# A four-layer attention and expert network on one core: order of the first statistics, place of the ternary layer, and batches of the returned rows

## The diff under test

It has three parts. First, `x` comes in by two DMAs, and VectorE takes the statistics of batch 0 of layer 0 ahead of `dve_prepare_keys` and `dve_prepare_values`. Second, in the layer-2 attention the round -4 is gone: the experts' rows are added and their statistics taken in the round in which they are applied, before the output of batch i-2 instead of behind it; GpSimd gathers one tile behind the statistics and one behind `pre`, with two tiles instead of four gathered ahead; `ln2_b` is added to all of `x` once by GpSimd, at the end of the self-attention. Third, the ternary layer runs five rounds behind inside the layer-3 attention, with the tokens as output rows, so that it needs no transposes and its bias is a second matmul.

```diff
@@ PreNorm.dve_stats
+                if self.more is not None:
                     tiles = x[:, 2 * b:2 * b + 2, :]
...
@@ XAttn.rounds
-                for i in range(-3 if self.ahead is None else -4, B + 4):
+                for i in range(-3, B + (4 if self.behind is None else 5)):
...
@@ XAttn.pe
                                 wait(p, ln_x_done, self.ln.r0 + i - 2)
+                                if self.behind is not None:
+                                    wait(p, self.behind.s.x_done, i - 5)
...
                     if has(2):
                         p.wait_ge(s.oT_done, self.m0 + P * b + P)
+                    if self.behind is not None and has(5):
+                        self.behind.pe(p, i - 5)
+                    if has(2):
                         for k in range(2):
...
@@ XAttn.dve
+                    if i == -3 and not self.first_before_keys:
+                        self.dve_prepare_keys(v)
+                    if has(-3) and self.ahead is not None:
+                        self.ahead.dve_stats(v, i + 3)
+                    if i == -3 and not self.first_before_keys:
+                        self.dve_prepare_values(v)
                     if has(2):
                         v.wait_ge(s.y_done, self.n0 + b + 1)
...
                         self.ln.dve_stats(v, b, u)
+                    if self.behind is not None:
+                        if i == -3:
+                            self.behind.dve_prepare(v)
+                        if has(5):
+                            self.behind.dve(v, i - 5)
                     if has(-3):
                         if self.ahead is not None:
                             self.ahead.dve_apply(v, i + 3)
                         self.pre.dve_stats(v, i + 3)
-                    if self.ahead is not None:
-                        if i == -4:
-                            self.dve_prepare_keys(v)
-                        if has(-4):
-                            self.ahead.dve_stats(v, i + 4)
-                        if i == -4:
-                            self.dve_prepare_values(v)
+                        if i == -3 and self.first_before_keys:
+                            self.dve_prepare_keys(v)
+                            self.dve_prepare_values(v)
@@ XAttn.pool
+                    if has(-3) and self.ahead is not None:
+                        self.ahead.pool_rstd(g, i + 3)
                     if has(2):
                         self.ln.pool_rstd(g, i - 2, u)
                         self.ln.pool_shift(g, i - 2, u)
                     if has(-3):
                         self.pre.pool_rstd(g, i + 3)
-                    if has(-4) and self.ahead is not None:
-                        self.ahead.pool_rstd(g, i + 4)
+                        if self.ahead is not None:
+                            self.ahead.pool_next(g, i + 3)
@@ ReturnNorm
                 self.stats_at[b] = marked(ins)
+                v.wait_ge(chain, self.stats_at[b])
+                for k in range(2):
+                    ins = v.scalar_tensor_tensor(return_xs[:, k, :], res[:, 2 * b + k, :], inner_mv[:, 2 * b + k, 0:1], K("ln2_g"),
+                                                 ALU.subtract, ALU.mult)
+                self.weighed_at = marked(ins)
...
-                if 2 * b + 4 < NT:
-                    self.x.pool_back(g, 2 * b + 4, 2 * b + 6)
+                self.x.pool_back(g, 2 * b + 2, min(2 * b + 3, NT))
+
+            def pool_next(self, g, b):
+                self.x.pool_back(g, 2 * b + 3, min(2 * b + 4, NT))
+
+            def pool_biased(self, g):
+
+                g.wait_ge(ln_x_done, self.residual.r0 + B)
+                g.wait_ge(ln_saved, self.residual.k0 + B)
+                g.tensor_tensor(x[:, :, :], x[:, :, :], K("ln2_b").unsqueeze(1).to_broadcast([128, NT, D]), ALU.add).then_inc(self.biased, 1)
 
             def dve_apply(self, v, b):
                 v.wait_ge(self.rstd_done, 2 * b + 2)
...
                 for k in range(2):
-                    ins = v.scalar_tensor_tensor(return_xs[:, k, :], res[:, 2 * b + k, :], inner_mv[:, 2 * b + k, 0:1],
-                                                 inner_rstd[:, 2 * b + k:2 * b + k + 1].to_broadcast([128, D]), ALU.subtract, ALU.mult)
+                    tile = x[:, 2 * b + k, :]
+                    ins = v.scalar_tensor_tensor(tile, return_xs[:, k, :], inner_rstd[:, 2 * b + k:2 * b + k + 1], tile, ALU.mult, ALU.add)
                 linked(v, ins)
-                w, c = (K(n).unsqueeze(1).to_broadcast([128, 2, D]) for n in ("ln2_g", "ln2_b"))
-                linked(v, v.tensor_tensor(return_xs, return_xs, w, ALU.mult))
-                linked(v, v.tensor_tensor(return_xs, return_xs, c, ALU.add))
-                tiles = x[:, 2 * b:2 * b + 2, :]
-                linked(v, v.tensor_tensor(tiles, tiles, return_xs, ALU.add))
@@ Ternary
+            def bank(self, b):
+                return ps[:, 7, 0:256] if b < B - 3 else ps[:, b % 2, 0:256]
+
+            def pe(self, p, b):
+                s, bank = self.s, self.bank(b)
+                if b == 0:
+                    p.wait_ge(s.w_done, 1)
+                p.wait_ge(ln_xT_done, self.before.t0 + b + 1)
+                wait(p, s.x_done, b)
+                for k in range(2):
+                    out = bank[:, 128 * k:128 * k + 128]
+                    p.matmul(out, xnT[:, TQ * b + 128 * k:TQ * b + 128 * k + 128], wq3[:, :], start=True, stop=False)
+                    ins = p.matmul(out, ones_row, K("b3_row"), start=False, stop=True)
+                ins.then_inc(s.o_raw, 1)
+
+            def dve(self, v, b):
+                s = self.s
+                v.wait_ge(s.o_raw, b + 1)
+                tiles = x[:, 2 * b:2 * b + 2, :]
+                v.tensor_tensor(tiles, tiles, self.bank(b).rearrange("p (a d) -> p a d", a=2), ALU.add).then_inc(s.x_done, 1)
@@ the engines' programs
-        pre0 = PreNorm(0, after=[(in_x, 16)])
+        pre0 = PreNorm(0, landed=[(in_x, 16)] + [(in_rest, 32)] * (B - 1))
...
-            sp.dma_start(x[:, :, :], t["x"]).then_inc(in_x, 16)
+            sp.dma_start(x[:, 0:2, :], t["x"][:, 0:2, :]).then_inc(in_x, 16)
+            sp.dma_start(x[:, 2:NT, :], t["x"][:, 2:NT, :]).then_inc(in_rest, 16)
...
@@ gpsimd
             selfa.pool(g)
+            a2.ahead.pool_biased(g)
             x1.pool(g)
             a2.pool_prepare(g)
-            x1.pool_back(g, 0, 4)
+            x1.pool_back(g, 0, 2)
             a2.pool(g)
```

More of the change, by code:

```diff
@@ L105, in packs @@
     cols.add("alpha", 1)
-    cols.add("b3", 1)
     cols.add("rows01_ones", TQ)
-    for n in ("bv2", "bo2", "fmb_row", "fcb"):
+    for n in ("bv2", "bo2", "fmb_row", "fcb", "b3_row"):
         cols.add(n, D)
@@ L304, in __init__ @@
                 self.o_raw = sem("tern_o_raw")
-                self.o_done = sem("tern_o_done")
-                self.t_done = sem("tern_t_done")
                 self.x_done = sem("tern_x_done")
@@ L493, in build, with __init__ @@
         class XAttn:
-            def __init__(self, layer, order, pre, ln, pe_after=(), sync_after=None, pool_after=(), ahead=None, keys_after=(), act_after=()):
+            def __init__(self, layer, order, pre, ln, pe_after=(), sync_after=None, pool_after=(), ahead=None, keys_after=(), act_after=(), behind=None):
                 self.pe_after, self.pool_after, self.ahead = pe_after, pool_after, ahead
+                self.behind = behind
+                self.first_before_keys = layer == 0
                 self.keys_after, self.act_after = keys_after or pe_after, act_after
@@ L1583, in build, with __init__ @@
         class ReturnNorm:
-            def __init__(self, experts):
-                self.x, self.rstd_done = experts, sem("return_rstd_done")
+            def __init__(self, experts, residual):
+                self.x, self.residual = experts, residual
+                self.rstd_done, self.biased = sem("return_rstd_done"), sem("return_biased")
                 self.stats_at = {}
@@ L1605, in pool_rstd @@
                 g.tensor_tensor(tiles, tiles, K("minus_half"), ALU.pow).then_inc(self.rstd_done, 1)
-                if 2 * b + 4 < NT:
-                    self.x.pool_back(g, 2 * b + 4, 2 * b + 6)
+                self.x.pool_back(g, 2 * b + 2, min(2 * b + 3, NT))
[5 more added lines that the diff above has]
+                g.tensor_tensor(x[:, :, :], x[:, :, :], K("ln2_b").unsqueeze(1).to_broadcast([128, NT, D]), ALU.add).then_inc(self.biased, 1)
             def dve_apply(self, v, b):
                 v.wait_ge(self.rstd_done, 2 * b + 2)
+                v.wait_ge(chain, self.weighed_at)
+                if b == 0:
+                    v.wait_ge(self.biased, 1)
                 for k in range(2):
-                    ins = v.scalar_tensor_tensor(return_xs[:, k, :], res[:, 2 * b + k, :], inner_mv[:, 2 * b + k, 0:1],
-                                                 inner_rstd[:, 2 * b + k:2 * b + k + 1].to_broadcast([128, D]), ALU.subtract, ALU.mult)
+                    tile = x[:, 2 * b + k, :]
```

(38 more changed lines are left out.)

## The program it belongs to

```python
x = x + _L0_xattn_ref(_layernorm(x), ctx, ctx, ...)
x = x + _L0_ffn_ref(_layernorm(x), ...)
x = x + _L1_xattn_ref(_layernorm(x), ctx, ctx, mask, ...)
x = x + _L1_ffn_ref(_layernorm(x), ...)      # ends with _layernorm(out1 + acc, ln2_g, ln2_b)
x = x + _L2_xattn_ref(_layernorm(x), ctx, ...)
x = x + _L2_ffn_ref(_layernorm(x), ...)
x = x + _L3_xattn_ref(ctx, ctx, _layernorm(x), ...)
x = x + _L3_ffn_ref(_layernorm(x), L3_ffn_weight, L3_ffn_alpha, L3_ffn_bias)

def _L3_ffn_ref(input, weight, alpha, bias):
    delta = 0.7 * jnp.mean(jnp.abs(weight))
    w_eff = jnp.where(weight > delta, 1.0, jnp.where(weight < -delta, -1.0, 0.0)) * alpha
    return jnp.einsum('bsd,od->bso', input, w_eff) + bias
```

## Baseline

| what | value |
|---|---|
| profiled execution: its own time, its span | 1182.38 us, 1180.6 us |
| TensorE granted clock, mean | 0.864 of full |
| busy TensorE, VectorE, ScalarE, GpSimd | 872.2, 675.8, 505.8, 531.7 us |
| shares of the chain that ended last: PE, DVE, issue, POOL, ACT, DMA | 52%, 21%, 10%, 6%, 6%, 5% |
| first attention, layer-2 attention, layer-3 attention, ternary layer (start to end, from the trace) | 0 to 118, 730 to 886, 1013 to 1166, 1166 to 1180.6 us |
| the DMA `choice_sums_odd<-xn` of 1024 KB at the start, from issue to landing | 15.7 us |

### One profiled run, no edit

The page is one execution under the profiler, slowest core; times in us unless marked ns, Lnnn a source line. Parts: engine busy times, 40 slices in busy tenths (PEclk is TensorE's granted clock), DMA queues, the critical chain, the costliest instruction groups (busy, mean ns, idle before and its releaser), DMA issues.

```text
span 1180.6 us, 17423 instructions
## 1 busy us (share of the span) xinstructions
PE 872.2 (74%) x5755; PEld 683.4 (58%) x5755; DVE 675.8 (57%) x1523; ACT 505.8 (43%) x1068; POOL 531.7 (45%) x631
## 2 busy tenths in 40 slices
PE   4897499987899799999854999146771166578885
PEld 2675389844567567666634998035650055356763
DVE  2774524386778756676526444567747813466642
ACT  2674055565344354554430554134552012445542
POOL 3353145386365534553322443875435137635420
PEclk8898599998999899999975999568885569789998
DMA  6000264211000000000014222100004213300001
GB/s 217 1 15 22 87 189 109 53 45 31 1 2 1 25 1 6 6 10 6 5 30 152 64 66 46 36 23 10 1 1 154 65 41 60 85 1 1 1 1 36
DMA packets 42694, 50.30 MB, mean 43 GB/s; under 512 B 8032, under 2 KB 35808, under 8 KB 42224
## 3 DMA queue, kind: packets, MB, share of 16 engines
q1 hardware_dynamic: 35184, 37.59, 9.6%
q0 software_dynamic: 7424, 11.61, 4.9%
HBM read 36.43 MB, written 12.75 MB: 42 GB/s over the span
## 4 chain that ended last, share of the span: by engine, by line
PE 52%; DVE 21%; issue 10%; POOL 6%; ACT 6%; DMA 5%; DVEq 0%; POOLq 0%; SPq 0%; ACTq 0%
PE ps L1183 7%; PE ps L1196 6%; PE ps L653 3%; PE ps L2048 3%; PE ps L2059 3%; PE ps L2062 3%; PE ps L2076 2%; PE ps L2092 2%; PE ps L641 2%; PE ps L695 2%; PE ps L697 2%; PE ps L718 2%; DVE nmax L780 1%; DVE nmax L2274 1%; PE ps L1868 1%
## 5 line engine op out<-in xcount | busy, mean ns | idle before, releaser
L1221 ACT ACTIVATE big<-ps,big 128x128 f32<-128x128 f32 x320 | 91.2, 368 | 114.5 <-PE ps L1183 114.5
L1137 POOL DMA_INDIRECT kblk<-rows,idx x80 | 81.9, 1024 | 128.5 <-PE ps L1167 69.8
L2274 DVE TENSOR_REDUCE nmax<-ps 128x2 f32<-128x512 f32 x128 | 82.3, 684 | 42.2 <-PE ps L2048 41.0
L2037 POOL TENSOR_TENSOR keys_r<-big,cw 128x1024 fp32r<-128x1024 f32 x32 | 60.7, 1897 | 78.6 <-PE ps L2062 78.2
L349 POOL TENSOR_SCALAR rstd<-mv 128x2 f32<-128x2 f32 x48 | 11.4, 236 | 184.5 <-DVE mv L344 183.7
L1183 PE MATMUL ps<-kblk,big 128*128 128x128 f32 x640 | 90.2, 286 | 4.1 <-issue 2.1
L1196 PE MATMUL ps<-big 128*128 128x128 f32 (+1 forms) x640 | 85.8, 277 | 0.8 <-DVE kblk L1266 0.4
L2204 ACT ACTIVATE big<-ps 128x1024 f32<-128x1024 f32 x64 | 64.7, 1025 | 50.4 <-PE ps L2062 50.4
L1183 PEld LDWEIGHTS ps<-kblk,big 128*128 128x128 f32 x640 | 81.0, 198 | 8.9 <-issue 6.6
L1196 PEld LDWEIGHTS ps<-big 128*128 128x128 f32 x640 | 78.1, 192 | 1.3 <-issue 0.6
L653 PE MATMUL ps<-xnT,big 128*128 128x256 f32 x192 | 60.5, 443 | 15.4 <-ACT big L735 8.6
(11 more groups left out here) (341 smaller groups left out, 2297.6 us busy)
## 6 DMA issues: line engine op xcount, KB each, us to landing
big<-in_experts SPq DMA_DIRECT2D x24, 578.0 KB, 6.0
results<-kblk SPq DMA_DIRECT2D x80, 64.0 KB
cw<-in_cols SPq DMA_DIRECT2D x1, 2143.0 KB, 14.2
big<-in_xw SPq DMA_DIRECT2D x3, 704.0 KB, 4.1
pT<-in_wide_w SPq DMA_DIRECT2D x1, 2048.0 KB, 9.5
kblk<-rows,idx POOLq DMA_INDIRECT x80
x<-in_x SPq DMA_DIRECT2D x1, 1024.0 KB, 8.1
choice_sums_odd<-xn SPq DMA_DIRECT2D x1, 1024.0 KB, 15.7
```

The lines of the kernel that those rows point to most:

```text
L1137: g.indirect_dma_start(tok_x[:, b % 4, :], None, self.rows, bass.IndirectOffsetOnAxis(ap=idx[:, b:b + 1], axis=0), bounds_check=N - 1, oob ...
L1221: ins = a.activation(tok_h[:, b % 2, c, :], ps[:, 2 + b % 2, 128 * c:128 * c + 128], self.gelu, bias=self.slot(b).bias1[:, c:c + 1])
L2274: v.tensor_reduce(nmax[:, n % 2, k, 2 * g:2 * g + 2], ps[:, k, :].rearrange("p (h k) -> p h k", h=2), X_AXIS, ALU.max, negate=True).then_i ...
```

## Expected

Three places, each bound differently, among them GpSimd's unbroken work before layer 2's first keys and TensorE in the layer-3 attention. 10.3 - 2 + 3 + 10 + 0.5 = 22 us, from 1184.4 to 1162 us, range 1150 to 1173.

## Measured

Change in run time: -0.6%.

The changed kernel takes 1174.61 us (median of 12 runs, 1166.59 to 1179.07); the kernel before has a median of 1183.16 us over its 12 runs beside them. The ratio is 0.994, 95% interval 0.991 to 0.9969: about 7 us faster, within 2%. The ratio leaves out the one slow run of the kernel before, 1768.24 us. The profiled execution took 1174.61 us, with a span of 1172.4 us.

What follows compares the result with a forecast made beforehand.

Steps and rivals of the forecast that it cites:

- the likeliest class: Whole kernel: a time within 2% of the kernel before, chance 0.53; faster by over 2% had 0.44, slower 0.03.
- 13 us: Layer-2 attention: 3 us gained ahead of the first keys and 10 us in rounds 1 to 4.
- the 8.3 counted on: Ternary layer: 10.3 us gained at the end, less 2 us for its work inside the layer-3 attention.
- I count 3 us: Layer-2 attention up to the first keys: fewer tiles gathered, but rounds of some 11 us instead of 8.3; 3 us gained.
- That work fits into this idle time: Layer-2 attention, rounds 1 to 4: VectorE's row work fills its 2.65 us idle before the output; 2.5 us each, 10 gained.
- some 12 us of work a round: Layer-2 attention, rounds 1 to 4: GpSimd's work, for which 2.5 us a round was counted instead of 3.6 at most.
- The way to slower: Layer-2 attention: the gather, landing and statistics series lengthens eight return rounds by 3 us, 24 us; kernel about 1187 us.
- The end: After the last transpose: a copy, four short matmuls and one addition remain, about 2 us instead of 12.2; 10.3 us gained.
- Four matmuls and an addition each, about 0.4 us: Layer-3 attention, rounds 5 to 9: ternary work added to each TensorE-bound round, costing 2 us in all.
- The start: Kernel start: VectorE's statistics leave the path, but GpSimd waits for the zeros' DMA until near 20.0; 0.5 us gained.

Runs made afterwards that it cites:

- the second part of the change alone: The kernel before with only the layer-2 attention's returned-rows change, two tiles gathered ahead and ln2_b added by GpSimd: 1177.22 us, ratio 0.9956.
- The third part alone: The kernel before with only the ternary layer run five rounds behind inside the layer-3 attention: 1177.73 us, ratio 0.9968.
- The first part alone: The kernel before with only x in two transfers and batch 0's statistics ahead of the keys' preparation: 1180.9 us, ratio 0.999.

## Afterwards

### Why the prediction was wrong

The forecast was 1162 us with a range of 1150 to 1173, a gain of 22 us; 7 us were measured (1174.61 us, ratio 0.994). The direction was right, the size three times too large, and the likeliest class, within 2%, came about.

**The main cause of the small gain is in the layer-2 attention: the experts' rows are asked for too late.** The forecast put 13 us there, the trace shows 2.4 (137.1 to 134.7 us from its memset to its last reduction of the scores), and the second part of the change alone gives a ratio of 0.9956 (0.9928 to 0.9984), and 2.3 us of this stage. GpSimd asks for a batch's second tile only when it is through with the layer norm of the batch before it. So gather, landing, addition, statistics, scaling and gather form one series, and VectorE waits 29.0 us in all for landed rows, against 3.1 before. With four tiles gathered ahead again, and nothing else altered, the wait is 3.0 us, the stage 127.8 us, and the whole kernel is at 0.983 of the one before; with two tiles ahead, but both gathered right behind the statistics, the stage is also 127.8 us and the ratio 0.985. This accounts for 6.9 of the 10.6 us that are missing in this stage. The other large miss is the ternary layer, which gave 3.8 us of the 8.3 counted on.

The steps of the prediction, one by one:

- *"I count 3 us" for the rounds ahead of the first keys.* It saw this series and put a round at 11 us; it takes 11.8. Measured from the stage's start, the first keys come 2.1 us earlier, but the first reduction 0.8 us later: VectorE takes its work in program order, and ahead of that reduction it waits 4.24 us for rows and takes a batch's statistics. With four tiles gathered ahead the first reduction comes 5.1 us earlier than before.
- *"That work fits into this idle time", 10 us in rounds 1 to 4.* This step failed. The additions and statistics were moved ahead of the output, into 2.65 us in which VectorE was idle, but the rows were not there yet: in round 3 VectorE waits 3.72 us, and the output is added behind the statistics. The eight reductions are 3.2 us closer together instead of 10. The late rows are only a small part of this: with four tiles ahead, the rows landed, the reductions take 81.1 us instead of 82.0 (85.3 before the change), and with both tiles gathered behind the statistics 79.3. So the term was too large by itself. It was also forecast that GpSimd would have some 12 us of work a round, and this was not followed up to TensorE: with the rows landed TensorE still stands idle 3.06 us in round 3, until GpSimd has made the keys at 812.10 behind two gathers. Before the change GpSimd had no gathers left in that round and made these keys at 813.04, TensorE using them at 820.05. How much of the missing time this is was not tested and stays open.
- *The way to slower, 24 us.* It named the series of gather, landing and statistics, while the forecast itself took it to be over with the first keys. Its price was added to the forecast of 1162 us, which keeps the gain of 13 us in the very rounds that it lengthens. Measured, the stage got no longer, but the series took most of its gain.
- *The end, "about 2 us in place of 12.2".* It took seven batches to be finished at the last transposes; six were. From there on it is 4.0 us (1166.15 to 1170.15): the last matmuls wait for the addition of the batch before, to 1168.57. From the last attention output's addition to the end of the span 8.6 us were saved, not 10.3 (and 12.2 less 2 is 10.2).
- *"Four matmuls and an addition each, about 0.4 us", 2 us in all.* Mis-sized. Each of these float32 matmuls is two instructions of TensorE, and the eight take 1.15 us (1135.12 to 1136.28), for they stand on TensorE's path between two rounds. The layer-3 attention's reductions took 3.3 us longer, and the last output's addition came another 1.5 us later against them. The third part alone gives 0.9968 (0.9936 to 0.9999), 3.8 us. With the matmuls moved into TensorE's idle 1.17 us ahead of the output, the reductions take 100.1 us, as before the change; the end of that kernel got 3.1 us longer by the moved wait.
- *The start, 0.5 us instead of 3.* Right in that the DMA of the zeros releases GpSimd, but the 0.5 us are not there: GpSimd's first step is at 20.90, against 20.84, and the DMA took 16.3 us instead of 15.7. The first part alone is at 0.999.

The first attention took 3.2 us longer in the profiled execution, but the layer-2 attention began 1.0 us earlier than before. The work was the same; TensorE was granted 1.2 GHz for 34 to 42 us of the changed kernel, and 2.4 GHz from 38 us on before. With the start as before and only the returned rows changed, the clock was nearly as late, and the first attention 1.8 us longer. So this is at least in part chance, and it was not counted to the change. The Trainium skill, "TensorE: Matmul & The Clock Gate", Part 1, says that the point at which the clock rises varies between runs of the same kernel; these executions, of kernels with the same code up to there, agree. Whether the start part shifts it as well stays open: in the five profiled executions with it the first attention's last reduction lay at 99.8 to 101.6 us, in the three without it at 97.7, 97.9 and 99.5.

### What to carry to other kernels

An operation moved into an engine's idle time is free only if its data are there then: ask when the transfer behind it is issued, and by whose release, before counting the idle time as filled. A refill that stands behind a wait on the consumer ties the two into one series; issuing the same gathers one step earlier in the issuer's program, with no buffer more, made this stage 6.9 us shorter. Follow an engine's added work to what stands behind it in its program: here gathers put ahead of the keys held TensorE. And count a layer's cost inside another by the instructions that the trace shows for such a matmul, at the place where the engine has idle time, not next to it.

### What was not expected of the hardware

VectorE's additions with two tensors from SBUF can stretch beside a GpSimd operation on large tensors. In round 2 of the layer-2 attention of the changed kernel, in the timelines of VectorE and GpSimd:

```profile
798.87 3.92 DVE L1289 SCALAR_TENSOR_TENSOR kblk<-kblk,rc_p 128x128 f32<-128x128 f32 x4
...
799.93 1.93 POOL L851 TENSOR_TENSOR keys_r<-big,cw 128x1024 fp32r<-128x1024 f32 x1
```

Four additions take 3.92 us, which took 1.48 us in round 3 of the kernel before (824.53); one of them has 2759 ns, and their median is 352 ns. With four tiles ahead the same four took 3.86 us at 796.01, beside the keys at 797.01. The Trainium skill, "GPSIMD Engine Reference", Key points, says that GpSimd shares its SBUF interfaces with VectorE and that they contend where a VectorE instruction has two SBUF inputs. The trace agrees, with 2.4 us for one such meeting; in the kernel before, where this work lay at another time in the round, its longest addition was 353 ns.

Stretches with the same code can differ by microseconds between executions. From the first attention's last reduction to the layer-2 memset it was 628.0 us in the changed kernel and 625.6 in the one with both tiles gathered behind the statistics, which differs from it only after that. From the first to the last reduction of the layer-3 attention it was 100.0 us in the kernel before and 102.4 in the one with only the returned rows changed, all of it in the first round. The layer-2 stage is steadier: with its code as before it took 137.1, 137.2 and 137.8 us in three executions, and with that of the change 134.7, 134.8 and 134.2. So its differences of 2.4 and 6.9 us are beyond this scatter.
